# A first tile with its own order of stages, and sums of squares by transposes

### Which function is being tuned?

```python
x = x + 0.5 * ffn(layernorm(x))
x = x + mixer(layernorm(x))
x = x + 0.5 * ffn(layernorm(x))

def mixer(x):
    h = x * rsqrt(mean(x*x) + EPS) * norm_w
    gate, hBC, dt = split(h @ in_proj_w.T)
    hid, B, C = split(silu(causal_conv(hBC, conv_w, conv_b)))     # 4 taps
    dt = softplus(dt + dt_bias); A_cs = cumsum(-exp(A_log) * dt)  # in each chunk
    Y_diag = ((C @ B.T) * exp(segsum)) @ (hid * dt)               # inside a chunk
    states = (B * exp(A_cs[-1] - A_cs)).T @ (hid * dt)            # carried over chunks
    Y_off = (C @ prev_states) * exp(A_cs)
    y = (Y_diag + Y_off + Dp * hid) * silu(gate)
    y = y * rsqrt(mean(y*y over a group of 1024 features) + EPS) * gnorm_w
    return x + y @ out_proj_w.T
```

### Which lines change?

- The first tile gets its own order. On TensorE: both hidden projections, turns of the hidden tile, turns of B, gate of the first half, turns of the decays, gate of the second half, products of B and C, chunk ends, chunk states. On ScalarE: two of the four silus of B and C ahead of the hidden silus, the other two between the taps, and the exponentials of the decays behind them. The copies of B, the decays and the chunk ends go from ScalarE to VectorE; the first gate's low part goes from VectorE to GpSimd.
- In the prologue, residual rows 4 to 7 go ahead of the second dt exponential; GpSimd's masks of the first tile no longer wait for the silus of B and C; the exponentials stand next to each other in the ScalarE's program, so that one change of its function table fewer is needed. Some bank uses are renamed.
- In the tail, the accumulated squares are transposed into two banks of X (eight 128x128 transposes), and VectorE sums their rows, in place of eight matmuls with a column of ones. They stand ahead of the first projection of C instead of behind it.

```diff
-        use("dttok0", "D", 0); use("dttok1", "R", 1); use("cstok0", "D", 1); use("cstok1", "R", 1)
-        use("dctok0", "D", 0); use("dctok1", "D", 1); use("ends", "R", 1)
+        use("dttok0", "D", 0); use("cstok0", "D", 1); use("dttok1", "R", 1); use("cstok1", "D", 0)
+        use("Bt0", "R", 1); use("Bt1", "R", 0)
+        use("dctok0", "D", 0); use("dctok1", "D", 1); use("ends", "D", 0)
...
                 if not last:
                     hid_next(0)
                 if opening:
-                    by_token("dctok", dtS[5], dc_ok, 0)
-                    by_token("dctok", dtS[5], dc_ok, 1)
-                    chunk_ends()
                     hid_next(1)
                 hid_tok(0)
                 hid_tok(1)
                 if opening:
+                    b_by_token()
+                    gate(0)
+                    by_token("dctok", dtS[5], dc_ok, 0)
+                    by_token("dctok", dtS[5], dc_ok, 1)
+                    gate(1)
                     group_products()
+                    chunk_ends()
...
                 chunk_states(0)
                 chunk_states(1)
-                if not last:
+                if not last and not opening:
                     gate(0)
-                gate(1)
+                if not opening:
+                    gate(1)
...
                 def squares():
                     pe.wait_ge(y_step, Y0 + 4 * TPG * (g + 1))
-                    ended("X", 0)
-                    for k in range(NT):
-                        mm = pe.matmul(psX[:, 0, k:k + 1], SQ[:, k * P:(k + 1) * P], ones[:], start=True, stop=True)
-                    mm.then_inc(l_full["X"][0], 1)
+                    for i in range(2):
+                        ended("X", i)
+                        for c in range(NCH):
+                            k = (i * NCH + c) * P
+                            mm = pe.transpose(psX[:, i, c * P:(c + 1) * P], SQ[:, k:k + P], ident[:])
+                        mm.then_inc(l_full["X"][i], 1)
...
                     share(1, 0)
                     share(0, 1)
+                    squares()
                     b_or_c(1, 0)
-                    squares()
                     b_or_c(1, 1)
...
             first_taps(1, 0)
+            for k in range(NCH, NT):
+                residual(k)
             dt_exp(1)
...
             first_taps(1, 1)
-            for k in range(NCH, NT):
-                residual(k)
             token_copy("dttok", 0, dtk)
             token_copy("cstok", 0, nct, -1.0)
-            token_copy("dttok", 1, dtk)
-            decay_to_end(0)
-            decay_to_end(1)
-            act.activation(dtS[6][:, 0:NT], dtS[4][:, P - 1::P], ACT.Exp).then_inc(dt_act, 1)
-            token_copy("cstok", 1, nct, -1.0)
...
+            next_bc_silu()
+            next_bc_silu()
+            first_hid_silu(0)
+            first_hid_silu(1)
+            token_copy("dttok", 1, dtk)
+            token_copy("cstok", 1, nct, -1.0)
...
+                def opened():
+
+                    act.wait_ge(scratch_out, 16 * NB)
+                    d_hid(0, 0)
+                    next_bc_silu()
+                    tap_next(0)
+                    tap_next(1)
+                    next_bc_silu()
+                    decay_to_end(0)
+                    decay_to_end(1)
+                    act.activation(dtS[0][:, 0:NT], dtS[4][:, P - 1::P], ACT.Exp).then_inc(dt_act, 1)
...
                 def mean_squares():
-                    dve.wait_ge(l_full["X"][0], 2 * g + 1)
-                    dve.tensor_scalar(vs[:], psX[:, 0, 0:NT], float(G) / DI, RMS_EPS, ALU.mult, ALU.add
-                                      ).then_inc(l_free["X"][0], 1)
+                    for i in range(2):
+                        dve.wait_ge(l_full["X"][i], 2 * g + 1)
+                        dve.tensor_reduce(ms[:, i * NCH:(i + 1) * NCH], psX[:, i].rearrange("p (c i) -> p c i", c=NCH), AX.X,
+                                          ALU.add).then_inc(l_free["X"][i], 1)
...
+                    dve.tensor_scalar(vs[:], ms[:], float(G) / DI, RMS_EPS, ALU.mult, ALU.add).then_inc(vs_ok, 1)
```

More of the change, by code:

```diff
@@ L139, in macaron @@
         negA, _ = put("neg_A", [P, 1], F32)
-        ones, _ = put("ones", [P, 1], F32)
         half, _ = put("minus_half", [P, 2, NT], F32)
         vs, _ = put("mean_sq", [P, NT], F32)
+        ms, _ = put("total_sq", [P, NT], F32)
         rg, _ = put("rms_factor", [P, NT], F32)
@@ L172, in macaron @@
         dtS = [put(f"dt_step{k}", [P, T], F32, at=yg_at + place * T * 4)[0]
-               for k, place in enumerate((4, 5, 6, 7, 0, 1))]
+               for k, place in enumerate((4, 5, 6, 7, 2, 3))]
         dtS.append(put("dt_step6", [P, T], F32, at=sg_at)[0])
@@ L198, in macaron @@
         PT = {"R": (0, 0), "P": (2, 2), "X": (3, 3), "D": (1, 1)}
-        PL = {"R": (0, 0), "P": (2, 2), "X": (2, 1), "D": (4, 4)}
+        PL = {"R": (0, 0), "P": (2, 2), "X": (2, 2), "D": (4, 4)}
         Y0, XD0, YS0 = 4, 1, 1
@@ L228, in macaron @@
         dh_ok = sem("D_hid_made")
-        y_step = sem("y_step"); r_ok = sem("rms_factor_made"); sq_zero = sem("sum_sq_cleared")
+        y_step = sem("y_step"); r_ok = sem("rms_factor_made"); vs_ok = sem("mean_squares_made"); sq_zero = sem("sum_sq_cleared")
         ys_hi = sem("ys_hi_made"); ys_ok = sem("ys_made"); ys_used = sem("ys_first_half_used")
@@ L280, in macaron @@
         for k in range(NCH, NT):
-            use(f"ffn0{k}", "XP"[(k - NCH) // 2], k % 2)
+            use(f"ffn0{k}", *(("X", 0), ("P", 0), ("P", 1), ("X", 1))[k - NCH])
         use("h0", "D", 1); use("bc00", "P", 0); use("bc10", "P", 1)
@@ L285, in macaron @@
         use("dt1", "D", 0); use("h1", "X", 0); use("bc01", "X", 1); use("bc11", "R", 0)
-        use("dttok0", "D", 0); use("dttok1", "R", 1); use("cstok0", "D", 1); use("cstok1", "R", 1)
-        use("dctok0", "D", 0); use("dctok1", "D", 1); use("ends", "R", 1)
-        for i in range(2):
-            use(f"Bt{i}", "D", i)
+        use("dttok0", "D", 0); use("cstok0", "D", 1); use("dttok1", "R", 1); use("cstok1", "D", 0)
+        use("Bt0", "R", 1); use("Bt1", "R", 0)
+        use("dctok0", "D", 0); use("dctok1", "D", 1); use("ends", "D", 0)
         BASE = {b: [seen[b, i] for i in range(2)] for b in BANKS}
@@ L417, in tail @@
                 apart(sp)
-                sp.wait_ge(l_full["X"][1], g + 1)
+                sp.wait_ge(l_full["X"][1], 2 * g + 2)
                 apart(sp)
@@ L554, in _ @@
             first("dt0", WTd, 0, opened=True)
+            ffn_first(4)
+            ffn_first(5)
             scored_first(3)
-            for k in range(NCH, NT):
-                ffn_first(k)
+            ffn_first(6)
+            ffn_first(7)
             pe.wait_ge(wth_lo, 1)
@@ L584, in chunk_ends @@
                 for j, k in enumerate(b * NCH + c + 1 for b in range(NB) for c in range(2)):
-                    mm = pe.matmul(bank("ends")[:, j * H:(j + 1) * H], dtS[6][:, k:k + 1].to_broadcast([P, P]), ident[:],
+                    mm = pe.matmul(bank("ends")[:, j * H:(j + 1) * H], dtS[0][:, k:k + 1].to_broadcast([P, P]), ident[:],
                                    start=True, stop=True)
@@ L588, in chunk_ends, with b_by_token @@
                 mm.then_inc(o_full[b][i], 1)
+            def b_by_token():
+                for i in range(2):
+                    pe.wait_ge(bc_ok, 2 * i + 1)
+                    ready(pe, f"Bt{i}")
+                    b, j, _ = ONCE[f"Bt{i}"]
+                    b_tok(bank(f"Bt{i}"), i).then_inc(o_full[b][j], 1)
             def group_products():
                 for i in range(2):
[L593 to L597, removed]
+                    freed(pe, f"Bt{i}")
+                pe.wait_ge(bc_ok, 2 * NB)
                 for i in range(2):
                     cb(psR[:, i], i).then_inc(cb_ok, 1)
-                for i in range(2):
-                    freed(pe, f"Bt{i}")
                 pe.wait_ge(const_ok, 1)
@@ L695, in mixture @@
                     freed(pe, f"low1{j}")
+                    if j == 0:
+                        pe.wait_ge(l_free["X"][1], 2 * (G - 1) + 1)
                     transposes(f"lsT1{j}", [LS[:, j]])
@@ L770, in tail @@
                         for i in range(2):
[L771 to L774, removed]
+                            pe.wait_ge(l_free["X"][i], 2 * g + 1)
                             b_tok(psX[:, i], i).then_inc(l_full["X"][i], 1)
@@ L953, in _, with next_bc_silu, first_hid_silu @@
             first_taps(1, 1)
-            for k in range(NCH, NT):
-                residual(k)
             token_copy("dttok", 0, dtk)
             token_copy("cstok", 0, nct, -1.0)
-            token_copy("dttok", 1, dtk)
-            decay_to_end(0)
-            decay_to_end(1)
-            act.activation(dtS[6][:, 0:NT], dtS[4][:, P - 1::P], ACT.Exp).then_inc(dt_act, 1)
-            token_copy("cstok", 1, nct, -1.0)
-            for b in range(NB):
+            bc_order = list(BC_ORDER)
+            def next_bc_silu():
+                q, b = bc_order.pop(0)
```

(94 more changed lines are left out.)

### What did one profiled run look like?

One profiled execution on the slowest core, in us unless ns is written; L12 is line 12 of the kernel. 1 busy time (PEld: TensorE's weight loads), 2 busy tenths in 40 slices (PEclk: granted clock), 3 DMA queues, 4 the chain that ended last, 5 costly groups with the idle time before them and its releaser, 6 DMA issues.

```text
span 1633.5 us, 35828 instructions
## 1 busy us (share of the span) xinstructions
PE 1605.9 (98%) x9768; PEld 1351.6 (83%) x9768; DVE 1203.7 (74%) x2314; ACT 1117.3 (68%) x2185; POOL 860.7 (53%) x560
## 2 busy tenths in 40 slices
PE   8899999999999999999999999999999999999998
PEld 6778888888888888888888888888888888888876
DVE  7678864888568884788748885588756887488865
ACT  6888844888268862888538893588727885388833
POOL 3157740777327771477516783077723776157720
PEclk9999999999999999999999999999999999999999
DMA  3243501443033520444114440243303442043301
GB/s 111 71 147 119 154 17 62 140 129 121 14 94 119 154 71 13 124 133 130 49 32 139 142 130 7 76 140 119 115 13 104 134 133 67 13 148 119 122 14 52
DMA packets 71996, 154.86 MB, mean 95 GB/s; under 512 B 8960, under 2 KB 25472, under 8 KB 71936
## 3 DMA queue, kind: packets, MB, share of 16 engines
q1 hardware_dynamic: 71936, 154.22, 30.1%
HBM read 151.57 MB, written 2.62 MB: 94 GB/s over the span
## 4 chain that ended last, share of the span: by engine, by line
PE 93%; DVE 3%; issue 2%; ACT 1%; DMA 0%; POOL 0%; ACTq 0%; SPq 0%; DVEq 0%; POOLq 0%
PE psP L449 47%; PE psD L729 20%; PE psD L668 7%; PE psX L675 6%; PE psX L635 5%; PE psX L614 3%; PE psX L748 1%; PE psR L457 1%; PE psP L471 1%; DVE hidT L1270 1%; DVE bn_st L1173 1%; DMA residual<-in_x 0%; PE psX L464 0%; PE psX L449 0%; DVE residual L1238 0%
## 5 line engine op out<-in xcount | busy, mean ns | idle before, releaser
L449 PE MATMUL psP<-hT_hi,wt_hid 128*128 128x512 f32 x1008 | 345.9, 404 | 0.0
L449 PE MATMUL psP<-hT_hi,wt_gate 128*128 128x512 f32 x1024 | 333.7, 397 | 3.8 <-DVE hidT L1270 3.6
L729 PE MATMUL psD<-wo_hi,yg_split 128*128 128x512 f32 x1024 | 326.8, 393 | 0.1
L1016 ACT ACTIVATE scores<-scores,neg_cs_tok 128x128 f32<-128x128 f32 x1024 | 319.3, 390 | 0.8
L1270 DVE SCALAR_TENSOR_TENSOR hidT<-psP,conv_w,hidT 128x511 f32<-128x511 f32 x378 | 282.5, 749 | 44.4 <-ACT hidT L798 20.4
L1629 POOL TENSOR_SCALAR_AFFINE_SELECT scores<-cs_rows 128x1024 f32<-128x1024 f32 x128 | 154.6, 1230 | 248.4 <-PE psD L668 207.9
L992 ACT ACTIVATE yg_split<-yg 128x512 fp32r<-128x512 f32 x128 | 80.0, 631 | 278.0 <-PE psD L729 223.1
L1651 POOL TENSOR_TENSOR hid_dt_decay<-hid_dt,decay_tok 128x384 f32<-128x384 f32 x128 | 104.2, 836 | 276.5 <-DVE hid_dt L1422 241.8
L449 PEld LDWEIGHTS psP<-hT_hi,wt_gate 128*128 128x128 f32 x1024 | 193.7, 189 | 43.1 <-issue 3.8
L729 PEld LDWEIGHTS psD<-wo_hi,yg_split 128*128 128x128 f32 x1024 | 192.2, 188 | 43.0 <-DVE yg_split L1393 2.4
L449 PEld LDWEIGHTS psP<-hT_hi,wt_hid 128*128 128x128 f32 x1008 | 190.2, 189 | 37.6
(11 more groups left out here) (211 smaller groups left out, 2823.8 us busy)
## 6 DMA issues: line engine op xcount, KB each, us to landing
cs_rows<-running_sums SPq DMA_DIRECT2D x128, 512.0 KB, 5.2
decay_rows<-running_sums SPq DMA_DIRECT2D x128, 192.0 KB, 3.4
raw_hid<-in_in_proj_t SPq DMA_DIRECT2D x66, 256.0 KB, 2.6
raw_gate<-in_in_proj_t SPq DMA_DIRECT2D x64, 256.0 KB, 5.5
wo_raw<-in_out_proj_t SPq DMA_DIRECT2D x64, 256.0 KB, 3.0
residual<-in_x SPq DMA_DIRECT2D x4, 512.0 KB, 5.8
raw_b<-in_in_proj_t SPq DMA_DIRECT2D x8, 256.0 KB, 2.6
raw_c<-in_in_proj_t SPq DMA_DIRECT2D x8, 256.0 KB, 2.8
```

Of the source, the lines that this page charges most:

```text
L449: last = pe.matmul(dst, w, h[:, a, cols], start=(n == 0), stop=(n == 3 * KD - 1))
L729: mm = pe.matmul(psD[:, m % 2], y, w[:, kt], start=(hf == 0 and n == 0), stop=(hf == 1 and n == 11))
L1016: last_i = act.activation(LM[:, h, b, c], LM[:, h, b, c], ACT.Exp, bias=nct[:, k, bass.ds(2 * t + h, 1)])
```

### How long did it take before?

| | before |
|---|---|
| median of three runs | 1634.31 us (1633.64 to 1638.33) |
| profiled execution | 1635.31 us, span 1633.5 us |
| PE busy | 1605.9 us (98%) |
| DVE busy | 1203.7 us (74%) |
| ACT busy | 1117.3 us (68%) |
| POOL busy | 860.7 us (53%) |
| chain that ended last, PE's share | 93% |
| PE busy from 60 to 70, 70 to 80, 80 to 90 us | 6.09, 8.61, 6.11 us of 10 |
| ACT busy in the same three stretches | 9.56, 9.31, 9.88 us of 10 |
| granted TensorE clock in the same three | 0.84, 0.99, 0.69 |

### What did the forecast say?

The prediction took TensorE, busy 98% of the span, to bound the kernel. From 1634.3 us it took 7 for the opening and 6.5 for the tails, added 0.5 for the last group: 1621.3 us, 1614 to 1628 in 8 of 10 cases.

### Faster or slower?

About level: a run takes 0.41% less time than it did.

| | before | changed |
|---|---|---|
| median | 1635.45 us (1633.64 to 1638.33, 6 runs) | 1629.12 us (1625.83 to 1631.33, 6 runs) |
| profiled execution, span | 1635.31 us, 1633.5 us | 1625.83 us, 1623.9 us |
| PE busy | 1605.9 us (98%) | 1598.4 us (98%) |
| DVE busy | 1203.7 us (74%) | 1224.1 us (75%) |
| ACT busy | 1117.3 us (68%) | 1113.3 us (69%) |

The ratio is 0.9959 with a 95% interval of 0.9945 to 0.9974: 6.3 us by the medians, where 13 us were forecast (1634.3 to 1621.3 us). The profiled execution is the fastest of the six, so its trace shows the change at its best. It answers the earlier trace rows as follows (TensorE's waits, 0 to 140 us: total us, times, longest us).

The account below looks back on a forecast made before the run.

Parts of the forecast that it names:

- The opening: From 60 to 97 us: TensorE's waits and lower clock hold about 13.5 us to be had; 7 us credited.
- TensorE bounds the kernel: Whole kernel: TensorE busy 98% of the span; only its idle time, lower clock or work that can be cut counts.
- The tails: Every group's end: transposes take 0.87 us for 1.68 us; eight groups give 6.5 us, less 0.5 for the last.
- Inside tile 0: Opening: 2 to 4 us idle stays before the first gate projection, 1 to 2 us before the state products.
- I credit 7 us of the 13.5: Opening, 60 to 97 us: 7 us gained after leaving some idle time and some time at the lower clock.
- The clock: Opening: projections run slowly after two of TensorE's waits; the lower clock costs about 1.6 + 2.7 us.
- The way to the other side: Opening tile: longer TensorE waits at lower clock and delayed second-half taps, 12 us together, 1640 us; slower 0.03.

### Why was the prediction wrong?

The kernel gained 6.3 us where 13 were forecast, and the main cause of what it gained is the sums of squares: put alone into the kernel before, they took it from 1634.60 to 1629.40 us (ratio 0.9963, interval 0.9949 to 0.9977). The opening, which was to give 7 us, gave nearly nothing: alone, with the prologue's moves, it measured a ratio of 0.9988 (0.9979 to 0.9998), 2 us of 1635, because tile 1 gave back what tile 0 had won: its loads were still issued as late as before, and behind two loads that nothing needed yet. With tile 1's loads put first the kernel took 1623.70 us, 10.9 us under the kernel before.

Point by point:

- That TensorE bounds the kernel, and that only its waits, its lower clock and work taken from it count, was right.
- The tails: eight transposes for eight one-column matmuls, 0.81 us each time, 6.5 us less 0.5 for the last group. The mechanism was right and the size near: the traces show 0.87 us for 1.68 us in the chain of a tail, and the sums alone measured 5.2 us: in their trace six groups took 1.1 us less each (1149.3 for 1155.9 us), and the last tail gave 2.2 us back at the lower clock. The last tail gives nothing, because the row sums that VectorE gained are 1.30 us in its chain and cost what the transposes save; with the last group's old sums put back the changed kernel kept its time (ratio 0.9957, against 0.9954).
- Inside tile 0 the forecast was right too, and even low. It left 2 to 4 us of idle time ahead of the first gate projection and 1 to 2 us later in the tile; the trace has 2.5 and 1.3 us. Tile 0's output products began 11.1 and 9.3 us earlier than before in the two traces of the changed kernel.
- The step that failed is "I credit 7 us of the 13.5". It ended its sum at tile 0 and took for granted that tile 1 follows at the old distance. It did not: the distance from tile 0's output products to tile 1's is 16.6 us before the change (110.30 - 93.67) and 20.8 and 24.4 us in these two traces, so that 6.9 and 1.6 us were left at tile 1. The 7 us were there in the fastest of the first six executions, and not as a rule. Tile 1's running-sum rows and gate weights are issued by SyncE, whose program stands still until the products of B and C are made; the new order puts these products behind both gate projections, so SyncE issued them at 80.5 us, as it had before at 80.0 us, behind two loads of B and C weights that nothing reads before 205 us. Before, the gate weights had landed by 88.3 us (issued at 80.97, 7.3 us on the way) and were first read at 94.2 us; after, ScalarE came for them early and idled 4.0 us. The diff and the kernel showed all of this: the products of B and C were moved, and SyncE's wait for them was left ahead of tile 1's loads.
- This is shown and not argued: with SyncE's wait and the two loads moved behind tile 1's rows and gate weights, and nothing else touched, the kernel took 1623.70 us, against 1628.47 us for the changed kernel beside it (ratios to the kernel before 0.9925 and 0.9954). The distance between the two tiles fell back to 16.7 us. With the wait left and only the two loads moved, the distance in the one trace was 17.2 us, and the time came out in between, 1625.50 us (ratio 0.9940, 0.9925 to 0.9955, which overlaps both). So, by that trace, the two transfers in front are most of the loss; what the late issue costs by itself is not shown.
- The clock was counted as 4.3 us to be had. Part of it stayed: behind the 2.5 us that TensorE still waits in tile 0, 12 matmuls took 2.98 us in one trace of the changed kernel and 4.58 us in another, and tile 1's 24 gate matmuls 5.78 and 8.00 us. Without tile 1's waits they took 5.46 us.
- The way to the other side that was named, longer waits for ScalarE in tile 0, did not come about. The loss was in tile 1 and came through the loads.

The Trainium skill, "DMA: Bandwidth & Descriptors", section "Issuing engines are not separate DMA queues", says that all transfers run on the same 16 DMA engines and interleave, whichever engine started them. Every load in these traces is issued by SyncE, so no run here tests the other engines. That transfers under way together slow each other fits the landing times: the gate weights, of the same size throughout, took 5.6 us to land with the B and C loads behind them, 7.3 us with these loads in front before the change, and 8.2 to 10.1 us with them in front in four traces with the new opening, where the decay rows also follow sooner (issued at 81.94 us, 86.77 before).

### What carries over to other kernels?

When a stage is pulled forward, follow its consumers one stage further: look up when the next stage's loads are issued, what the issuing queue waits for ahead of them, and whether that wait was pulled forward as well. A wait in an in-order queue holds everything behind it, so loads that are needed first go ahead of waits for work that has moved back, and ahead of loads that are needed later. A wait that is cut short may also still leave TensorE's clock down behind it, so a part of the clock's loss is not to be counted as won until the wait is gone.

### What had not been expected of the hardware

- The same wait was followed by different clocks. TensorE idled 2.5 us ahead of tile 0's first gate projection in all traces with the new opening, and the 12 matmuls behind it took 2.98, 3.01 and 3.01 us in three of them and 4.21, 4.22 and 4.58 us in the other three. The granted clock from 66 to 80 us was 1.00 in the trace with 2.98 us and 0.88 in that with 4.58 us, a mean over time at the upper and at the lower of its two levels. In the prologue, 12 matmuls behind a wait of 1.2 us took 3.00 and 3.01 us in the two traces of the changed kernel and 4.42 to 4.59 us in the four of its variants.
- In the last tail a wait of 3.8 us was followed by 4.85 us for 12 matmuls in one trace and by 2.77 us in another of the same kernel, and a wait of 2.7 us by 2.77 us before the change and 3.95 us in a variant. A saving or a loss of 2 us in one trace is therefore no verdict on a change.
- A one-column matmul is no cheap way to sum over partitions here: the eight took 1.68 us, with 16 weight loads of 192 ns each, and eight 128x128 transposes 0.87 us.
